# Loading and normalising x of batch 1 earlier in the start of a gated cross-attention and feed-forward kernel

**Profiler page.** The page is one execution under the profiler, slowest core; times in us unless marked ns, Lnnn a source line. Parts: engine busy times, 40 slices in busy tenths (PEclk is TensorE's granted clock), DMA queues, the critical chain, the costliest instruction groups (busy, mean ns, idle before and its releaser), DMA issues.

```text
span 361.8 us, 6566 instructions
## 1 busy us (share of the span) xinstructions
PE 349.2 (97%) x2360; PEld 237.2 (66%) x2360; DVE 323.6 (89%) x618; ACT 287.1 (79%) x493; POOL 148.9 (41%) x202
## 2 busy tenths in 40 slices
PE   8989989999999998999999999999999999999995
PEld 2656767887886885554434444444548888888884
DVE  3599999999999978999996967988779999999996
ACT  1376879889886975879789898989799999999520
POOL 2645578778789791069637246540000000000000
PEclk9899999999999999999999999999999999999999
DMA  7999998576312363767679992300292999995226
GB/s 225 371 407 403 395 322 280 200 221 224 119 18 101 119 218 130 321 261 311 285 296 364 339 402 97 111 5 3 101 391 84 361 419 423 427 423 220 89 117 234
DMA packets 25843, 88.97 MB, mean 246 GB/s; under 512 B 2449, under 2 KB 14225, under 8 KB 17362
## 3 DMA queue, kind: packets, MB, share of 16 engines
q1 hardware_dynamic: 25152, 88.09, 64.0%
q10 hardware_dynamic: 658, 0.46, 0.5%
HBM read 57.08 MB, written 31.46 MB: 245 GB/s over the span
## 4 chain that ended last, share of the span: by engine, by line
PE 63%; DVE 19%; ACT 8%; POOL 5%; issue 4%; DVEq 0%; ACTq 0%; POOLq 0%
PE PS L1565 20%; PE PS L1520 15%; PE PS L1395 6%; PE PS L1334 6%; DVE hmax L1112 6%; ACT ring L767 5%; PE PS L1518 4%; PE PS L1319 3%; DVE hmax L897 2%; PE PS L1376 2%; PE PS L1343 2%; DVE ring L1081 2%; PE PS L1355 2%; POOL ring L533 2%; POOL w1q L535 1%
## 5 line engine op out<-in xcount | busy, mean ns | idle before, releaser
L747 ACT ACTIVATE ring<-PS,bias,sc 128x512 f32<-128x512 f32 x128 | 98.9, 779 | 16.5 <-PE PS L1518 4.5
L1112 DVE TENSOR_REDUCE hmax<-ring 128x1 f32<-128x2048 f32 x30 | 66.5, 2271 | 2.7 <-ACT ring L747 2.7
L767 ACT ACTIVATE ring<-ring,sc 128x2048 int16<-128x2048 f32 x29 | 55.6, 1987 | 0.0
L1520 PE MATMUL PS<-mid,w1q 128*128 128x512 bf16 x256 | 55.4, 379 | 0.0
L1518 PE MATMUL PS<-mid,w1q 128*128 128x512 bf16 x244 | 53.7, 379 | 0.5 <-DVE mid L1099 0.5
L1520 PEld LDWEIGHTS PS<-mid,w1q 128*128 128x128 bf16 x256 | 25.0, 98 | 30.2
L1518 PEld LDWEIGHTS PS<-mid,w1q 128*128 128x128 bf16 x244 | 23.6, 98 | 28.8 <-ACT ring L747 0.9
L1565 PE MATMUL PS<-w2q,ring 128*128 128x256 f16 x336 | 39.0, 273 | 0.0
L1242 DVE SCALAR_TENSOR_TENSOR X<-PS,sc,X 128x512 f32<-128x512 f32 x48 | 35.6, 753 | 0.0
L1565 PEld LDWEIGHTS PS<-w2q,ring 128*128 128x128 f16 x336 | 32.9, 98 | 4.0
L1395 PEld LDWEIGHTS PS<-w2q,ring 128*128 128x128 f32 x256 | 29.2, 192 | 6.7 <-issue 6.7
(11 more groups left out here) (157 smaller groups left out, 634.6 us busy)
## 6 DMA issues: line engine op xcount, KB each, us to landing
spilled_hidden<-ring SPq DMA_DIRECT2D x20, 1024.0 KB, 4.5
ring<-spilled_hidden SPq DMA_DIRECT2D x20, 1024.0 KB, 8.7
ring<-in_ctxT SPq DMA_DIRECT2D x8, 1024.0 KB, 4.8
ring<-in_ctx SPq DMA_DIRECT2D x8, 896.0 KB, 9.1
X<-in_x SPq DMA_DIRECT2D x7, 1024.0 KB, 9.5
out<-X SPq DMA_DIRECT2D x7, 1024.0 KB, 9.3
ring<-in_w1T SPq DMA_DIRECT2D x4, 1024.0 KB, 13.1
ring<-in_w2T SPq DMA_DIRECT2D x8, 512.0 KB, 3.5
```

The source lines that it names most:

```text
L747: nc.scalar.activation(ring[:, s * CH + c, (h % CH) * N:(h % CH + 1) * N], PS[:, hidden_bank(s, h), :], ACT.Gelu, scale=SC1, bias=bias1[:, ...
L767: nc.scalar.activation(ring16[:, s * CH + c, 0:CW], ring[:, s * CH + c, :], ACT.Copy, scale=ISH).then_inc(hy_done, n)
L1112: V.tensor_reduce(hmax[:, bass.ds(CH * g + c, 1)], ring[:, s * CH + c, :], AX.X, ALU.max, apply_absolute_value=True).then_inc(hm_done, 1)
L1520: mm = nc.tensor.matmul(hidden.rearrange("p (i t w) -> p i t w", i=NT, t=NT), w, turned_block(g, k), start=(k == 0), stop=(k == NH - 1))
```

**Starting point.**

| what | value |
|---|---|
| time, median of 3 runs | 363.52 us (363.42 to 363.9) |
| span of the profiled execution | 361.8 us |
| TensorE matmul busy | 349.2 us (97%) |
| VectorE busy | 323.6 us (89%) |
| ScalarE busy | 287.1 us (79%) |
| GpSimd busy | 148.9 us (41%) |
| moved by DMA | 88.97 MB, mean 246 GB/s |

**Reference program.**

```python
def _channel_attention(qm, km, vm, scale):
    b, n, c = qm.shape
    d = c // N_HEADS
    qh = qm.reshape(b, n, N_HEADS, d).transpose(0, 2, 3, 1)   
    ...
    scores = jnp.einsum('bhdn,bhen->bhde', qh, kh) * scale
    attn = jax.nn.softmax(scores, axis=-1)
    out = jnp.einsum('bhde,bhen->bhdn', attn, vh)
...
att_global = _channel_attention(q * wqg + bqg, k * wkg + bkg, v * wvg + bvg, scale)
att_local = _channel_attention(q * wql + bql, k * wkl + bkl, v * wvl + bvl, scale)
return 2.0 * (att_global + att_local) * wp + bp
...
x = x + tanh(g_xattn[0]) * _L0_xattn_ref(_layernorm(x), ctx_1024, ctx_1024, ...)
x = x + tanh(g_ffn[0]) * _L0_ffn_ref(_layernorm(x), w1, b1, w2, b2)
```

**Change tried.** The load of x of batch 1 is issued ahead of the keys of batch 0. GpSimd makes the constants of batches 0 and 1 before it sums any keys. ScalarE normalises its two tiles of batch 1 ahead of copying the left rows of batch 0. VectorE takes the statistics of batch 1 ahead of normalising its two tiles of batch 0, and normalises its two tiles of batch 1 right after them, ahead of its first reading of the Gram product. TensorE makes nine instead of six occupying products after the wait for the constants of batch 0.

```diff
             sp.dma_start(X[:, 0, 2:4, :], x_v[0][:, 2:4, :]).then_inc(x_in[0], 16)
+            load_x(1)
             load_k(0)
-            load_x(1)
             load_k(1)
...
             pool.wait_ge(consts, 9)
+            rstd_x(0)
+            rstd_x(1)
             for b in range(-2, B + 1):
-                if b + 2 < B:
+                if b >= 0 and b + 2 < B:
                     rstd_x(b + 2)
...
+            normalise(1)
             left_rows(0)
-            normalise(1)
             exponentials(0)
...
             statistics(0)
             weight_constants()
+            statistics(1)
             normalise(0)
-            statistics(1)
+            normalise(1)
             dve.wait_ge(blocks_in, 32)
...
                 if b == -1:
                     key_rows(0)
-                    normalise(1)
...
             pe.wait_ge(nmr_done, 1)
-            occupy(6)
+            occupy(9)
             pe.wait_ge(ident_ready, 1)
```

**After the run.** New time over old: 1.0058, so slower.

| what | before | changed |
|---|---|---|
| time, median | 363.79 us (5 runs, 363.42 to 363.90) | 365.47 us (5 runs, 365.46 to 367.17) |
| ratio to before | 1 | 1.0058, 95% interval 1.004 to 1.0076 |
| span of the profiled execution | 361.8 us | 363.7 us |

A forecast was written before the change was run, and what follows sets the result against it. No engine is full in the first 25 us; a chain from the first Gram product to the statistics of batch 2 decides. +1.2 - 0.95 = +0.25 us gave 363.8 us, range 362.7 to 365.1.

The forecast's parts named there:

- the start of the work on batch 1: VectorE, early chain: statistics of batch 1 take 2.5 us from x's arrival, about 9.5 us; GpSimd's second set begins near 13.5.
- merely fill that wait: TensorE before the first Gram product: three more occupying products fill the loads' wait; product starts near 14.5 instead of 13.67.
- +1.2 us: GpSimd's key sums of batch 0 end at 19.0 instead of 15.4, so rank terms start near 20.9 instead of 19.67.
- The collision named as the way to slower: VectorE's tiles of batch 1 and GpSimd's key sums hold each other up: rank terms another 0.9 us later, 364.7 us.
- The give-back: VectorE's first weighting (1.83 us against 0.88): key sums of batch 1 should end before it, giving back about 0.95 us.
- That a delay reaches the end unchanged: Whole kernel: whatever the early chain loses or gains by 49 us is expected to reach the end.
- a TensorE without gaps from 49 us on: TensorE from 49 us on: runs without gaps, the ground for expecting the early loss or gain to reach the end.

**Why the prediction was wrong.**

**The main cause** is the wait for the gates, two numbers, by one of which VectorE scales its weight constants. The change puts the statistics of batch 1 behind these constants and ahead of VectorE's two tiles of batch 0. x of batch 1 landed at about 9.8 us (issued at 1.63, landed 8.2 later), but the gates landed at 10.16 instead of 8.50, and the statistics started at 11.01. All that the rank terms need came late with them: the first Gram product (TensorE's product of the normalised tiles of batch 0 with the keys) ended 2.85 us later than before (20.25 against 17.40 us), GpSimd's sums of the keys over the rows 4.94 later (20.37 against 15.43), and the rank terms, which TensorE adds and which need both, started at 22.51 instead of 19.67. Of the 2.85 us, 1.13 is the Gram product's later start and 1.72 its longer run, 5.45 instead of 3.73 us: TensorE had been idle for 2.58 us, and the granted clock was 0.50 from 15 to 18 us. 0.95 us came back later; the remaining 1.89 us is the difference of the spans, 363.7 - 361.8. With the weight constants moved behind the normalised tiles, the product started at 14.02 us and ran at clock 1.00, the key sums ended at 18.52, and the kernel took 364.32 us, 1.0013 of before (1.0003 to 1.0024), instead of 1.0058. Why the clock fell in the one case and not in the other is not shown.

**The step that failed** was the start of the work on batch 1: its statistics were put at the arrival of x, with no term for what VectorE waits for ahead of them, and nine instead of six occupying products, whose values are not used, were to "merely fill that wait", with the Gram product near 14.5 us, only 0.8 later, and as short as before. It failed in three ways:

- The Gram product's wait did not end with the keys, which had landed at 13.9 us, but with VectorE's tiles of batch 0, done at 14.65. These had been put near 13.5, by the arrival of x alone. The order in the diff also puts the weight constants ahead of the statistics of batch 1, and their wait for the gates had half a microsecond of idle VectorE before the change, when nothing of use stood behind it. In the changed kernel the statistics started 1.2 us after x had landed; with the weight constants moved they started at 9.16 us, when x had just landed (0.7 earlier than in the changed kernel).
- The products were taken as a fixed time. The 13 before the change took 4.67 us, mostly at granted clock 0.50 (9.4 to 12.4 us); the 16 after it took 3.67 us at 1.00. So they ended at 12.2 us, and the lower level fell on the Gram product instead of on work that is thrown away. With 21 in place of nine they ended near 17 us and held the Gram product up: 366.36 us. The Trainium skill, "TensorE: Matmul & The Clock Gate", section "Loop structure matters more than you think", warns that TensorE goes cold in a long wait for a load, so that the products behind it run slowly. The trace of the changed kernel agrees, with 2.58 us idle and then 0.50, though its wait was for VectorE; the kernel before does not show this order, as its clock fell at 9.4 us under a busy TensorE.
- The key sums, from which the prediction got its +1.2 us, were mis-sized by the same late statistics. They were put at 15.4 to 19.0 us, with the rank terms near 20.9; they ran from 16.63 to 20.37.

**Two waits ended together.** The key sums ended 0.12 us after the Gram product. With GpSimd's order put back they ended at 17.62 us, and the rank terms moved by only 0.48 us, as much as the Gram product's start: the Gram product by itself held them. No run shows the reverse, late key sums with an early Gram product. By the rows of the changed kernel the rank terms could then have started at about 22.4 us at the earliest (an estimate: the key sums' product starts at 20.42 and takes 1.07, and from VectorE's step behind it to the rank terms are 0.87), so the late key sums alone would explain nearly the whole delay as well. In all traced kernels but one the rank terms start 2.26 to 2.29 us after the end of the Gram product; in these the key sums had ended before it or, in the changed kernel, 0.12 us after it.

**The collision named as the way to slower** took place: VectorE's two tiles of batch 1 took 2.57 us beside the key sums instead of 0.99. In the changed kernel they were done at 19.3 us, before the Gram product ended at 20.25, and cost the rank terms nothing. With the weight constants moved, where the Gram product ended at 17.83 us, they and the weight constants (1.31 instead of 0.36 us) kept VectorE from it until 18.84: there the rank terms came 3.17 us after its end, 0.9 more than elsewhere; about half of that the key sums, which ended at 18.52, would have cost alone (an estimate).

**The give-back was right**: the forecast was 0.95 us, and the first weighting took 0.87 instead of 1.83 us, since the key sums of batch 1 had ended at 25.25 us, before it began at 26.11. With the key sums of batch 0 early again, those of batch 1 met the weighting once more, and an instruction of 0.17 us took 1.18. The Trainium skill, "SBUF — State Buffer", section "Who interferes with whom", says that VectorE and GpSimd share a pair of ports which one instruction holds to its end, and that a VectorE instruction with two SBUF operands is among those that can be blocked. The rows agree: that instruction reads two SBUF operands, and ended with the key sum beside it.

**That a delay reaches the end unchanged** held for the changed kernel: 1.89 us at the first weighting, at 49 us and in the span. The premise, a TensorE without gaps from 49 us on, holds to 107 us (57.00 us busy of 57 before the change) and not from 125 to 145 (18.18 of 20). And in two variants more was lost later: with only the loads swapped 0.23 us at the first weighting became 0.7 in the span, and with the weight constants moved 0.37 became 0.8. Both lost the rest near 180 us, where TensorE waited 0.76 and 0.74 us for VectorE instead of 0.29; no run shows why.

**Left open:** whether the load order alone costs as much in some executions. With only the loads swapped, the traced execution took 364.36 us with the rank terms 0.30 us late, but the median of seven was 365.67, 1.0038 of before (1.0018 to 1.0058). Against it stands that all ten executions with the same load order and the weight constants moved took 364.02 to 365.00 us.

**What to carry to other kernels.**

When work is moved ahead in an engine's fixed order, follow what already stands ahead of it there: a wait on a small load that was hidden becomes a wait of everything behind it. Filler that keeps TensorE busy has to reach the moment at which its work can start and end there, and its length depends on the clock, which in five of the eight traces here fell under the filler itself; so work out when the last operand is ready, on every engine that makes one, and look at the granted clock of the first products behind it. Where two waits may end together, a run that removes one of them and gains little does not clear it; the run that removes the other belongs beside it. An early finish on one engine can pay by letting another's instruction run undisturbed, as the 0.95 us here did, and is lost when the order is put back.

**What the runs showed of the hardware.**

- Seven of the eight traces of this kernel and its variants show a stretch at the granted clock of 0.50 between 4 and 20 us, one shows none. It fell while TensorE was busy with occupying products in five of them (before the change from 9.4 to 12.4 us), behind 2.58 and 2.06 us of idle time in two, and after 1.82 us idle it stayed at 1.00. Idle time alone does not tell when it falls.
- What the lower level costs depends on what it falls on. The same Gram product took 5.45 us where it met it and 3.73 where it did not. With 21 occupying products and the key sums early, the two executions with a mean granted clock of 0.999 and 1.000 took 365.50 us and the four at 0.993 to 0.995 took 367.25 to 367.55; with the weight constants moved, six at 1.000 took 364.25 to 364.63 us and four at 0.994 took 364.02 to 365.00. Where the lower level fell in the untraced ones is not known.
- A small load came later when another load stood beside it. The gates, 1 KB on ScalarE's queue, landed at 8.50 us with the keys next in SyncE's queue and at 9.55 to 10.16 with x of batch 1 next. From 7 to 8 us ScalarE's queue moved 163 packets beside the keys and 51 beside x. The Trainium skill, "DMA: Bandwidth & Descriptors", section "Queues, rings and completion order", says that a DMA engine takes turns between queues a whole packet at a time; larger packets of x would then make a small load wait longer, which fits, but no run here varied the packet size alone.
